# A graph network with neighbour gather and three attention layers: 23 of 25 neighbours gathered, disjoint edge matrices in two layers

## Chip, cores and metric

One core of one Trainium2 chip. The metric is the device time of one execution of the program, in microseconds (us); lower is better. The kernel before takes 2549.03 us (median of 3 runs, 2546.05 to 2551.43).

## What is computed

Eight independent graphs (batches) of 1024 nodes with 128 features each go through a neighbour maximum (layer 0) and three graph attention layers; each layer adds to x. Cut to what matters:

```python
# layer 0: x[8,1024,128], adj[8,1024,1024]; S = 25
vals, idx = top_k(where(adj != 0, -arange(N), -inf), S)   # the first 25 neighbours
agg = max over valid neighbours of h[idx]
agg = where(degree <= S, max(agg, 0), agg)
x = x + relu(concat([h, agg]) @ W0 + b0)                  # h = relu(layernorm(x))
# layers 1 and 3 (one head), layer 2 (four heads of 32 columns, with a bias)
wh = relu(layernorm(x)) @ W
e  = leaky_relu(s1[:, None] + s2[None, :], 0.2)           # s1 = wh @ a1, s2 = wh @ a2
p  = softmax(where(adj > 0, e, -9e15), axis=neighbours)
x  = x + elu(p @ wh)   (layer 1)     x = x + p @ wh   (layers 2, 3)
```

## The kernel before

**Attention without exponentials per edge.** Since leaky_relu is linear on either side of zero, an edge is either *steep* (s1 + s2 > 0) or *flat*, and exp(e) is a product of a factor of the row and one of the neighbour. So the kernel needs two sums per node: over its steep edges of f1*wh, and over its flat edges of f2*wh. `edges` holds the steep edges as a 0/1 matrix in bf16, `mask` all edges. `part` holds the columns [f1*wh, f1 | -f2*wh, -f2], 129 + 129 of them in layers 1 and 3, split in three bf16 parts; `npart` holds +f2*wh, f2. A tile is 128 nodes. For each of the 8 tiles of the result (i) and each of the 8 tiles of neighbours (j), TensorE runs three matmuls of `edges` by the 258 columns (L1357) and three of `mask` by the 129 of `npart` (L1362); all edges minus the steep ones are the flat ones. Layer 2 does this for its heads in two groups, with 66 columns, for i from 0 to 15.

Ahead of that, ScalarE writes a rough `edges` (L996), and VectorE takes the minimum with `mask` (L659, `mark_edges`), tile by tile; the first result tile (i = 0) follows it j by j. VectorE also makes the third part (L727) and `npart` (L730). After each pair of tiles ScalarE scales both sums (L1061) and VectorE adds, divides and accumulates (L763 to L805); after layers 1 and 2 it works out the layernorm in two halves of four tiles (`norm`, L465 to L487), each followed by ScalarE's normalized `h` (L937) and TensorE's transposes (L1201).

**The neighbour maximum.** For each node 25 neighbours count. The first FIRST = 21 *rows* come by gather: VectorE makes a list of row numbers per tile (`list_sets`, L526 to L538), from codes by TensorE (`make_codes`, L1175); GpSimd issues FIRST indirect DMAs per tile (`gather`, L444), each with one row per node, in three slots; VectorE takes the maximum over the FIRST rows (`take_maximum`, L552). Ahead of each tile's gather a 1x1 addition (L436) stands on GpSimd, in a loop over batches 1 to 7. The remaining NP = S - FIRST = 4 neighbours of each node are *selected*: VectorE makes a 0/1 matrix (`pick`, L583), TensorE multiplies 24 times with 512 columns (`unit`, L1186), VectorE folds the result into `aggT` (`fold`, L592, L595). There are NU = 8 units per batch, 4 per half (512 nodes). The gathered maxima are turned by TensorE (L1201 with `agg`) and joined in `join` (L603); then `sage` (L1214) multiplies with W0.

**Order.** All is written by hand in each engine's program. `turn(b)` runs layers 0 to 3 of batch b, and beside them the neighbour work of batch b+1, and, for the tiles numbered 8 and 9 (the first two), of b+2. Tables name the place: the key is (layer, i), i = -1 stands ahead of the layer, and the value is the tile or unit: MAXIMA, LISTS, CODES, ONE_HOTS (picks), UNIT_MAXIMA (folds), RANKS (which neighbour of a node each one is, L1161), NEAR, TURNS (transposes of adj). In `beside`, VectorE does fold, pick, near, maximum and list in this order, and then waits for the sums of an odd i. TensorE's `make_codes(t)` waits until the list of tile t-1 is done, since both use `ps_code`. Turns 0 to 5 are a loop; turn 6 has no work for b+2, turn 7 none for other batches.

## Time and profile before

| | before |
|---|---|
| median of 3 runs | 2549.03 us |
| the profiled execution | 2545.59 us, span 2543.7 us |
| TensorE, VectorE, ScalarE, GpSimd busy | 70%, 64%, 42%, 55% of the span |
| mean granted TensorE clock | 0.834 of full speed |
| starts of the wh matmuls of layer 1 in turns 1 to 5 | 600.02, 891.72, 1188.47, 1482.29, 1778.96 us |

The profile was taken in an execution of 2545.59 us; the span is from its first instruction to its last. Busy shares are means over stages with different limits, so the stages are read one by one. A turn is a little under 300 us; the turn looked at below is that of batch 3, whose layer 1 begins at 1188 us.

### The profile page before, as it was taken

Reading aid. Unit: us, or ns where it says so; the run is one execution under the profiler, and the core shown is the slowest. Engines: PE = TensorE matmul, PEld = TensorE weight load, DVE = VectorE, ACT = ScalarE, POOL = GpSimd, SP = SyncE. Lnnn points to the kernel's source line nnn. Section 1 sums busy time; section 2 is a strip of 40 time slices with the busy share of each in tenths; the row PEclk is TensorE's granted clock in tenths of the full one; section 3 lists DMA queues with packets and bytes.
Section 4 is the critical chain, followed back from the end, with each engine's and each line's share of the span. In section 5 each row is a group of like instructions: output and inputs, shape, how many; then the busy total and the mean of one; then the engine's idle time right before and its main releaser. Section 6 shows DMA issues by size and latency. Waiting matters only on the chain.

```text
span 2543.7 us, 52213 instructions
## 1 busy us (share of the span) xinstructions
PE 1792.1 (70%) x20391; PEld 1364.9 (54%) x20437; DVE 1628.1 (64%) x3861; ACT 1056.3 (42%) x2129; POOL 1399.7 (55%) x1423
## 2 busy tenths in 40 slices
PE   1315677786877785786877967687857868778766
PEld 1212454664664653655655745656636646556565
DVE  5355577656687467755686467864787566874573
ACT  1320336434373244544264243642455343632473
POOL 3777677526766367545675267563675366760000
PEclk7557788887988888987888979887989979888888
DMA  4555222213222222113221132122221222210000
GB/s 165 179 180 145 81 71 66 47 40 83 72 51 60 65 67 65 39 55 78 69 56 47 49 76 68 46 62 65 67 66 40 49 82 61 48 47 15 1 3 9
DMA packets 100885, 167.51 MB, mean 66 GB/s; under 512 B 25234, under 2 KB 66836, under 8 KB 98580
## 3 DMA queue, kind: packets, MB, share of 16 engines
q0 software_dynamic: 43008, 88.17, 14.8%
q1 hardware_dynamic: 57620, 75.84, 8.8%
q8 instruction: 171, 2.80, 0.4%
q14 instruction: 86, 0.70, 0.1%
HBM read 138.74 MB, written 25.17 MB: 64 GB/s over the span
## 4 chain that ended last, share of the span: by engine, by line
PE 47%; DVE 31%; ACT 11%; issue 8%; DMA 2%; SPq 1%; DVEq 0%; ACTq 0%
PE ps_acc L1357 16%; PE ps_acc L1362 8%; PE ps_s L1186 6%; PE ps_s L1161 5%; ACT edges L996 5%; DVE agg L552 4%; DVE edges L659 3%; PE ps_acc L1301 3%; DVE top L532 3%; PE ps_x L1269 2%; DVE cols L702 2%; PE ps_x L1201 2%; DVE codes L535 2%; ACT cols L1061 2%; DMA adj_in<-in_adj_dram 2%
## 5 line engine op out<-in xcount | busy, mean ns | idle before, releaser
L444 POOL DMA_INDIRECT gathered<-h_table,index x1344 | 1379.8, 1027 | 442.9 <-issue 390.0
L1357 PE MATMUL ps_acc<-part,edges 128*128 128x66 bf16 (+1 forms) x9216 | 839.2, 226 | 150.1 <-DVE edges L659 139.8
L1357 PEld LDWEIGHTS ps_acc<-part,edges 128*128 128x128 bf16 x9216 | 540.8, 101 | 191.6 <-DVE edges L659 96.2
L1362 PE MATMUL ps_acc<-npart,mask 128*128 128x129 bf16 (+1 forms) x6144 | 625.7, 213 | 0.0
L1362 PEld LDWEIGHTS ps_acc<-npart,mask 128*128 128x128 bf16 x6144 | 437.7, 101 | 30.9
L1061 ACT ACTIVATE cols<-ps_acc,t_neg 128x33 f32<-128x33 f32 (+1 forms) x384 | 129.7, 347 | 753.6 <-PE ps_acc L1362 752.9
L1186 PE MATMUL ps_s<-edges,h_part 128*128 128x512 bf16 x1305 | 321.9, 409 | 123.5 <-DVE edges L583 120.9
L552 DVE TENSOR_REDUCE agg<-gathered 128x128 f32<-128x2688 f32 x64 | 305.0, 4765 | 0.0
L1186 PEld LDWEIGHTS ps_s<-edges,h_part 128*128 128x128 bf16 x1344 | 137.5, 104 | 297.6 <-issue 114.1
L996 ACT ACTIVATE edges<-ps_x,s_steep 128x1024 bf16<-128x1024 f32 x224 | 236.1, 1122 | 83.5 <-PE ps_x L1269 46.4
L436 POOL TENSOR_TENSOR idle<-idle 1x1 f32<-1x1 f32 x64 | 17.3, 271 | 450.7 <-DVE index L538 450.0
L659 DVE TENSOR_TENSOR edges<-edges,mask 128x1024 bf16<-128x1024 bf16 x352 | 228.0, 690 | 52.7 <-ACT edges L996 50.3
L763 DVE TENSOR_TENSOR cols<-cols 128x258 f32<-128x258 f32 (+1 forms) x128 | 46.0, 360 | 227.2 <-ACT cols L1061 226.5
L1201 PE MATMUL ps_x<-ident,h 128*128 128x128 f32 x256 | 78.2, 381 | 143.1 <-ACT h L937 140.7
L1161 PE MATMUL ps_s<-near,minus_one 128*128 128x256 bf16 x896 | 147.4, 299 | 41.5 <-ACT ranks L969 41.5
L954 ACT ACTIVATE near<-ps_mask 128x1024 bf16<-128x1024 bf16 x64 | 65.9, 1029 | 248.8 <-PE ps_mask L1149 244.5
L622 DVE TENSOR_SCALAR mask<-ranks 128x2048 bf16<-128x2048 f16 x32 | 22.4, 707 | 209.9 <-ACT cols L1061 209.9
L937 ACT ACTIVATE h<-xc,shift,rstd 128x128 f32<-128x128 f32 x192 | 78.9, 485 | 152.7 <-DVE shift L487 152.7
L996 ACT ACTIVATE edges<-ps_s,s_steep 128x1024 bf16<-128x1024 f32 x128 | 137.7, 1207 | 0.0
L1201 PEld LDWEIGHTS ps_x<-ident,h 128*128 128x128 f32 x256 | 39.4, 164 | 181.7 <-ACT h L937 140.9
L1061 ACT ACTIVATE cols<-ps_acc,t_pos 128x33 f32<-128x33 f32 (+1 forms) x384 | 129.2, 347 | 0.0
L1161 PEld LDWEIGHTS ps_s<-near,minus_one 128*128 128x128 bf16 x896 | 93.8, 107 | 60.7 <-issue 43.7
(138 smaller groups left out, 2311.2 us busy)
## 6 DMA issues: line engine op xcount, KB each, us to landing
...
```

What stands on the lines that cost most here:

```text
L444: nc.gpsimd.indirect_dma_start(out=gathered[:, t % SLOTS, k * C:(k + 1) * C], out_offset=None, in_=rows, in_offset=bass.IndirectOffsetOnAx ...
L532: step(nc.vector.max(out=top[:, 8 * r:8 * r + 8], in_=codes[:, :]))
L552: nc.vector.tensor_reduce(agg[:, t, :], gathered[:, t % SLOTS, :].rearrange("p (k c) -> p c k", k=FIRST), AX.X, ALU.max).then_inc(gather_f ...
L659: ins = nc.vector.tensor_tensor(edges[:, g, t, :], edges[:, g, t, :], mask[:, t, :], ALU.min)
L937: nc.scalar.activation(dst[:, t, :], src[:, t, :], ACT.Relu, bias=shift[:, k, t:t + 1], scale=rstd[:, k, t:t + 1]).then_inc(h_ready, 1)
L996: nc.scalar.activation(edges[:, g, t, :], s1_row(k).rearrange("p a n -> p (a n)"), ACT.Relu, bias=s2_steep[:, at:at + 1], scale=STEEP).the ...
L1061: ins = nc.scalar.activation(halves[:, i % 4, s, g * D1:(g + 1) * D1], acc[:, g, s, :], ACT.Copy, scale=e[:, at:at + 1])
L1161: ins = nc.tensor.matmul(ps_s[:, r % 2, j % 2 * 2 * P:(j % 2 + 1) * 2 * P].rearrange("p (t n) -> p t n", t=2), minus_one[:, 0:1].to_broadc ...
L1186: ins = nc.tensor.matmul(unit_out[u], h0_part[:, k, j, :], one_hots[half][:, u % 2, j, :], start=(j == k == 0), stop=(j == T - 1 and k == 2))
L1201: ins = nc.tensor.transpose(ps_x[:, half, t % 4 * P:(t % 4 + 1) * P], src[:, t, :], ident[:, :])
L1357: nc.tensor.matmul(acc[:, g * 2 * D1:(g + 1) * 2 * D1], edges[:, g0 + g, j, t * P:(t + 1) * P], part[:, k, at:at + 2 * D1], start=(j == g ...
L1362: ins = nc.tensor.matmul(acc_v[:, :, 1, :], mask[:, j, t * P:(t + 1) * P], npart[:, k, at:at + HG * D1].rearrange("p (h d) -> p h d", h=HG ...
```

## The change

- FIRST is 23, so NP is 2 and NU is 4: 23 gathered rows per tile, 4 units per batch, 2 per half. Units 0 and 1 stand in layer 2, units 2 and 3 in layer 3; `UNITS` and the picks and folds in other places are gone.
- In layers 1 and 3 `split_edges` takes the place of `mark_edges`: after the minimum with `mask`, a second VectorE operation writes `mask - edges` to `edges[:, 2]`, the flat edges. `part` holds +f2*wh, `npart` is not made, and each (i, j) takes six matmuls of 129 columns.
- `agg` holds four tiles. The first half of the gathered maxima is turned at (2, 10) and joined at (2, 13). The last maximum (tile 7), the turning and the joining of the second half stand in the next turn, between the layernorms of the two halves of layer 0; `sage` is split by halves likewise.
- The tables place maxima, lists, codes and ranks at other points.
- The 1x1 addition ahead of each gather is gone, and GpSimd's loop over batches is written out.
- The layernorm statistics of the whole input share the room of `cols`.

```diff
-FIRST = 21
+FIRST = 23
-    AGG_TURNS = (5, 7)
+    AGG_TURN = (2, 10)
+    AGG_JOIN = (2, 13)
-        (1, 3): (4, (0, 1)), (1, 4): (4, (2, 3)), (2, 9): (6, (0, 1)), (2, 10): (6, (2, 3)),
+        (1, 3): (4, (0, 1)), (1, 4): (4, (2, 3)), (2, 8): (6, (0, 1)), (2, 9): (6, (2, 3)),
-    NEAR = {(1, 5): (4, 5), (2, 11): (6, 7), (3, 6): (8, 9)}
-    CODES = {(1, 0): 2, (1, 1): 3, (1, 6): 4, (1, 7): 5, (2, 12): 6, (2, 13): 7, (3, 7): 8}
-    LISTS = {(1, 0): 2, (1, 2): 3, (1, 6): 4, (2, -1): 5, (2, 12): 6, (2, 14): 7, (3, 7): 8}
-    MAXIMA = {(1, 0): 0, (1, 3): 1, (2, -1): 2, (2, 0): 3, (2, 8): 4, (2, 14): 5, (3, 0): 6, (3, 5): 7}
-    UNITS = {(3, 0): 6, (3, 2): 7}
-    ONE_HOTS = {(1, 4): 2, (1, 6): 3, (2, 12): 4, (2, 14): 5, (3, 0): 7}
-    UNIT_MAXIMA = {(1, 0): 0, (1, 2): 1, (2, -1): 2, (3, 0): 5, (3, 2): 6, (3, 4): 7}
+    NEAR = {(1, 5): (4, 5), (2, 10): (6, 7), (3, 6): (8, 9)}
+    CODES = {(1, 0): 2, (1, 1): 3, (1, 6): 4, (2, -1): 5, (2, 12): 6, (2, 15): 7, (3, 7): 8}
+    LISTS = {(1, 0): 2, (1, 2): 3, (1, 6): 4, (2, -1): 5, (2, 12): 6, (2, 15): 7, (3, 7): 8}
+    MAXIMA = {(1, 0): 0, (1, 7): 1, (2, 0): 2, (2, 7): 3, (3, 0): 4, (3, 1): 5, (3, 7): 6}
+    ONE_HOTS = {(1, 4): 0, (1, 6): 1, (2, 11): 2, (2, 13): 3}
+    UNIT_MAXIMA = {(2, -1): 0, (3, 0): 3}
...
-                nc.gpsimd.tensor_tensor(idle[:, 1:2], idle[:, 0:1], idle[:, 0:1], ALU.add)\
-                  .then_inc(idle_done, 1)
-                pool.wait_ge(gather_free, 1)
                 pool.wait_ge(gather_free, b * T + t + (t < 2))
-                pool.wait_ge(idle_done, b * T + t + 1)
...
-            with pool.Fori(1, B) as b:
+            for b in range(1, B):
...
+                def split_edges(tiles):
+                    for t in tiles:
+                        dve.wait_ge(rough_ready, b * NR + rough_count(G0[layer], t))
+                        nc.vector.tensor_tensor(edges[:, 0, t, :], edges[:, 0, t, :], mask[:, t, :], ALU.min)\
+                          .then_inc(steep_marked, 1)
+                        dve.wait_ge(steep_marked, b * (2 * T) + (layer == 3) * T + t + 1)
+                        nc.vector.tensor_tensor(edges[:, 2, t, :], mask[:, t, :], edges[:, 0, t, :], ALU.subtract)\
+                          .then_inc(edges_ready, 1)
...
-                    for u in (0, 1):
-                        pick(b + 1, u)
                 if more and layer == 3:
                     fold(b + 1, NP)
-                    pick(b + 1, NP + 2)
...
+                    if layer != 2:
+                        ins.then_inc(nparts_ready, 1)
+                        split_edges(range(c * TC, (c + 1) * TC))
+                        continue
...
+                    if half:
+                        take_maximum(b, T - 1)
+                        join(b, 1)
                     dve.wait_ge(sage_ps, 2 * b + half + 1)
...
+            def turn_agg(b, half):
+                pe.wait_ge(gather_free, b * T + (half + 1) * (T // 2) + 2)
+                first = isinstance(b, int) and b == 0
+                pe.wait_ge(turned_sb, b * 8 + 2 if half else 1 if first else (b - 1) * 8 + 6)
+                for t in range(4 * half, 4 * half + 4):
+                    ins = nc.tensor.transpose(ps_x[:, half, t % 4 * P:(t % 4 + 1) * P], agg[:, t % 4, :], ident[:, :])
+                ins.then_inc(agg_ps, 1)
...
+                        if layer != 2:
+                            for k in range(3):
+                                for side in range(2):
+                                    at = j * WJ + side * D1
+                                    ins = nc.tensor.matmul(acc[:, side * D1:(side + 1) * D1],
+                                                           edges[:, 2 * side, j, t * P:(t + 1) * P],
+                                                           part[:, k, at:at + D1], start=(j == k == side == 0),
+                                                           stop=(j == T - 1 and k == 2), skip_group_check=True)
+                            continue
```

**VectorE at the start of a turn.** Before, the two halves of layer 0 follow each other (the rows between are one half's layernorm):

```order
L820 SCALAR_TENSOR_TENSOR xc<-ps_s,x_next 128x512 [waits rows_stored0,sage_ps]
L465 BN_STATS stats<-xc 128x6 [waits sage_used]
...
L487 SCALAR_TENSOR_TENSOR shift<-meanvar,rstd 128x4 [waits chain_done]
L817 REGISTER_ALU
L820 SCALAR_TENSOR_TENSOR xc<-ps_s,x_next 128x512 [waits rows_stored1,sage_ps]
```

In the changed kernel (L835 is the former L820, L481 the former L487):

```order
L481 SCALAR_TENSOR_TENSOR shift<-meanvar,rstd 128x4 [waits chain_done]
L551 ISA [waits agg_ps]
L552 TENSOR_REDUCE agg<-gathered 128x128 [waits gather_done1]
L601 ISA
L602 REGISTER_ALU [waits unit_used]
L603 TENSOR_TENSOR aggT<-aggT,ps_x 128x512 [waits agg_ps]
L835 SCALAR_TENSOR_TENSOR xc<-ps_s,x_next 128x512 [waits rows_stored1,sage_ps]
```

A maximum and a join now stand between the halves, and between these two TensorE's transposes, whose end `agg_ps` counts.

**VectorE ahead of layer 1's tiles.** Before, two picks, and per half of the tiles the third part, `npart` and four minima:

```order
L583 TENSOR_SCALAR edges<-ranks 128x4096 [waits rank_kept] x2
L727 TENSOR_TENSOR part<-cols,part 128x1032 [waits rest_ready,mid_ready]
L730 TENSOR_SCALAR npart<-part 128x3x516 [waits chain_done]
L657 ISA
L659 TENSOR_TENSOR edges<-edges,mask 128x1024 [waits rough_ready]
```

In the changed kernel no picks, no `npart`, and two operations per tile (four such pairs per half):

```order
L734 TENSOR_TENSOR part<-cols,part 128x1032 [waits rest_ready,mid_ready]
L655 ISA
L656 TENSOR_TENSOR edges<-edges,mask 128x1024 [waits rough_ready]
L658 REGISTER_ALU
L659 TENSOR_TENSOR edges<-mask,edges 128x1024 [waits steep_marked]
```

The second of each pair waits for the first, and TensorE's first tile waits for the second (`edges_ready`).

**TensorE, one tile of neighbours in layers 1 and 3.** Before:

```order
L1357 MATMUL ps_acc<-part,edges 128x258 x3
L1362 MATMUL ps_acc<-npart,mask 128x129 x3
```

In the changed kernel one result tile (eight tiles of neighbours) reads:

```order
L1372 MATMUL ps_acc<-part,edges 128x129 x48
```

## Rows read from the trace of the kernel before

**Rows 1.** The page: the chain that ended last, by engine.
```profile
PE 47%; DVE 31%; ACT 11%; issue 8%; DMA 2%; SPq 1%; DVEq 0%; ACTq 0%
```
**Rows 2.** Windows (busy us of PE, PEld, DVE, ACT, POOL; granted clock; DMA): turn 3.
```profile
1187.00:1481.00 294.00, 221.49 (x2550) 169.81 (x2555) 196.93 (x458) 128.83 (x259) 175.69 (x177) 0.86 0.23 60
```
**Rows 3.** Timeline of TensorE, layer 1 (start, duration, instructions, idle before).
```profile
1226.41 0.49 PE L1357 MATMUL ps_acc<-part,edges 128*128 128x258 bf16 x3
1226.74 0.33 PE L1362 MATMUL ps_acc<-npart,mask 128*128 128x129 bf16 x3
1226.91 0.49 PE L1357 MATMUL ps_acc<-part,edges 128*128 128x258 bf16 x3
...
1229.91 0.61 PE L1149 MATMUL ps_mask<-ident_bf,adj_bf 128*128 128x128 bf16 x8
1230.36 0.49 PE L1357 MATMUL ps_acc<-part,edges 128*128 128x258 bf16 x3
...
1263.46 0.53 PE L1362 MATMUL ps_acc<-npart,mask 128*128 128x129 bf16 x3
```
**Rows 4.** Timeline of TensorE: where it waits in layers 1 and 3.
```profile
1225.24 0.35 PE L1175 MATMUL ps_small<-quad_bits,near 128*128 128x32 bf16 x8 [1.04 <-DVE index L538]
...
1261.77 0.38 PE L1175 MATMUL ps_small<-quad_bits,near 128*128 128x32 bf16 x8 [7.10 <-DVE index L538]
...
1412.27 5.13 PE L1186 MATMUL ps_s<-edges,h_part 128*128 128x512 bf16 x23
...
1429.62 0.28 PE L1161 MATMUL ps_s<-near,before 128*128 128x256 bf16 x1 [3.32 <-DVE aggT L595]
```
**Rows 5.** Timeline of VectorE, from layer 1's edges to list 2.
```profile
1205.33 2.36 DVE L583 TENSOR_SCALAR edges<-ranks 128x4096 bf16<-128x4096 f16 x2
1207.61 1.21 DVE L727 TENSOR_TENSOR part<-cols,part 128x1032 bf16<-128x1032 f32 x1
...
1209.48 2.54 DVE L659 TENSOR_TENSOR edges<-edges,mask 128x1024 bf16<-128x1024 bf16 x4
1211.94 1.22 DVE L727 TENSOR_TENSOR part<-cols,part 128x1032 bf16<-128x1032 f32 x1
...
1216.87 4.74 DVE L552 TENSOR_REDUCE agg<-gathered 128x128 f32<-128x2688 f32 x1
1221.53 0.41 DVE L526 SCALAR_TENSOR_TENSOR codes<-ps_small,code_base 128x256 f32<-128x256 f32 x1
```
**Rows 6.** Timelines at the start of the turn: VectorE, TensorE, ScalarE.
```profile
1175.05 0.69 DVE L820 SCALAR_TENSOR_TENSOR xc<-ps_s,x_next 128x512 f32<-128x512 f32 x1 [3.01 <-issue]
1179.64 0.69 DVE L820 SCALAR_TENSOR_TENSOR xc<-ps_s,x_next 128x512 f32<-128x512 f32 x1
...
1180.21 1.63 PE L1201 MATMUL ps_x<-ident,h 128*128 128x128 f32 x4 [8.03 <-ACT h L937]
...
1185.05 1.63 PE L1201 MATMUL ps_x<-ident,h 128*128 128x128 f32 x4 [1.07 <-ACT h L937]
...
1173.22 1.05 ACT L946 ACTIVATE adj_bf<-adj_in 128x1024 bf16<-128x1024 int32 x1
```
**Rows 7.** Timelines: the ends of layers 1 and 2 (VectorE, ScalarE), and layer 3's last sums.
```profile
1285.89 1.32 DVE L670 TENSOR_TENSOR wh<-wh,b_all 128x1120 f32<-128x1120 f32 x1
...
1371.76 0.29 DVE L763 TENSOR_TENSOR cols<-cols 128x132 f32<-128x132 f32 x1
...
1276.94 1.65 ACT L937 ACTIVATE h<-xc,shift,rstd 128x128 f32<-128x128 f32 x4 [3.66 <-DVE shift L487]
...
1459.64 0.69 DVE L622 TENSOR_SCALAR mask<-ranks 128x2048 bf16<-128x2048 f16 x1 [6.98 <-ACT cols L1061]
```
**Rows 8.** Groups of GpSimd's instructions from 600 to 2070 us.
```profile
L444 POOL DMA_INDIRECT gathered<-h_table,index x840 | 863.7, 1028 | 274.8 <-issue 243.8 <-POOL idle L436 29.5 <-DVE agg L552 1.6
L436 POOL TENSOR_TENSOR idle<-idle 1x1 f32<-1x1 f32 x40 | 9.8, 244 | 322.4 <-DVE index L538 322.0
```
**Rows 9.** Timeline of GpSimd: the first gather.
```profile
38.58 1.11 POOL L444 DMA_INDIRECT gathered<-h_table,index  x1 [0.91 <-POOL idle L436]
```

More of the change, by code:

```diff
@@ L748, in attention @@
                         beside(b, layer, i, more2)
-                        if layer == 3 and i == T - 1:
+                        if (layer, i) == AGG_JOIN:
                             join(b + 1, 0)
@@ L920, in _ @@
             list_sets(1, 0)
-            take_maximum(0, 7)
-            for half in range(2):
-                join(0, half)
+            take_maximum(0, 6)
             list_sets(1, 1)
@@ L1226, in sage_h, with sage_agg @@
                     sage_part(0, t, hT, stop=False)
[L1228 to L1234 removed]
+            def sage_agg(b, half):
+                if half:
+                    turn_agg(b, 1)
+                pe.wait_ge(agg_sb, 2 * b + half + 1)
+                for t in range(4 * half, 4 * half + 4):
+                    ins = sage_part(1, t, aggT, stop=(t % 4 == 3))
+                ins.then_inc(sage_ps, 1)
             def beside(b, layer, i, more2):
[L1238 to L1242 removed]
                 if (layer, i) in CODES:
@@ L1274, in attention @@
                 for half in range(2):
-                    turn_features(b, layer + 1, half, h, b * (3 * T) + (B + layer - 1) * T)
+                    if more and layer == 3 and not half:
+                        pe.wait_ge(agg_sb, 2 * b + 3)
+                    turn_features(b, layer, half, h, b * (3 * T) + (B + layer - 1) * T)
                     if more and not half:
@@ L1331, in attention @@
                         turn_early(b + 1, H0_TURNS.index(i))
-                    if more and layer == 3 and i in AGG_TURNS:
-                        turn_early(b + 1, 2 + AGG_TURNS.index(i))
+                    if more and (layer, i) == AGG_TURN:
+                        turn_agg(b + 1, 0)
                     if more and layer == 3 and i == T - 1:
@@ L1374, in turn @@
             def turn(b, more, more2):
[L1375 removed]
+                sage_agg(b, 1)
                 for layer in (1, 2, 3):
```

127 lines of the change are left out of this document (59 added, 68 removed).

## The prediction

> **What bounds the kernel now.** I read the page first: the chain that ended last is made of TensorE (47%) and VectorE (31%) by turns [rows 1]. Then the window of a turn [rows 2]: of 294 us TensorE is busy 221, VectorE 197 and GpSimd 176. No engine is full, so no share tells what the change is worth; the engines wait for each other, and the stages have to be walked through. In the timelines I looked for three things: what a result tile costs on TensorE [rows 3], where TensorE waits for VectorE's side work [rows 4], and where VectorE is late [rows 7]. In layers 1 and 3 TensorE sets the pace between waits; at the layers' ends it is VectorE, with maxima (4.7 us) and lists in front of the last sums.
>
> The sum is made against the profiled execution, 2545.6 us (span 2543.7), 3.4 us below the median of the runs.
>
> **TensorE's terms.** One (i, j) takes 0.50 us (1226.41 to 1226.91), so a result tile takes 8 x 0.50 = 4.0 us. Its three matmuls of 129 columns take 0.17 us (1226.74 to 1226.91), 57 ns each, at the full clock; 48 of them make 2.7 us, 1.3 less per tile, 14 tiles per turn without the two first ones. At the lower level of the clock, where the row of three at 1263.46 reads 0.53 us instead of 0.33, 48 take about 5.2 us [rows 3]. The new stream changes its weights at each 129 columns, while in the row every second group has a wide matmul to load under; nearer to it are the transposes, eight matmuls of 128 columns with eight different weights in 0.45 us (1229.91 to 1230.36), 56 ns each. I take 57.
> The Trainium skill speaks against this step: "TensorE: Matmul & The Clock Gate", section "Back-to-back issue gap", gives about 81 ns per matmul for a sustained stream of weight loads and matmuls of 128 columns. By that figure a tile would take 3.9 us by estimate, and the split would gain next to nothing.
> Four units of 24 matmuls go per turn, 5.13 us each [rows 4]. Two of them (layer 3, i = 0 and 2) stand between result tiles with waits around them (the 3.32 us wait at 1429.62 for a fold goes with them).
>
> **VectorE's terms.** Picks are 1.14 us each (2.28 from 1205.33 to 1207.61), folds 0.6. A minimum costs 0.61 us from start to start (four in 2.46), the second operation of the same shape the same, plus about 0.12 because it waits for the first to end: 1.34 per tile. A half of the tiles then takes 1.14 + 4 x 1.34 = 6.5 us, against 4.33 now (1207.61 to about 1211.94), so the edges are ready 4.3 us later per layer, less the picks: 2.0 later in layer 1 and 2.8 later in layer 3. A maximum grows from 4.66 us (1216.87 to 1221.53) by 23/21 to 5.1; a list takes 3.6 (1221.53 to the release at 1225.24) [rows 4, 5].
>
> **The turn, stage by stage** (times of turn 3 in the rows, each shift against the stage before it):
> 1. *Start of the turn: +12.3.* Now the halves' transposes begin 4.84 us apart [rows 6]. In the changed kernel VectorE does half 0 (4.6), a maximum (5.1), then waits for four transposes (1.3 with its signals), joins (0.7), and TensorE's half of sage (2.0) ends at 14 us. Queued behind the latter are TensorE's adjacency transposes (1.0); ScalarE needs them for its copy and cast (1.9) ahead of half 0's `h`. So half 0's transposes begin 17.5 us after VectorE's first operation, not 5.2 (1175.05 to 1180.21). In turn 7, without adjacency work, it is +9.4.
> 2. *Layer 1: -5.3.* Edges are ready at 1218.3 in the row's time, and TensorE, with no unit in front, ends its first tile right behind them, 5 us early. It gets nothing for it: `make_codes` of tile 3 at (1, 1) waits for list 2, which now comes after the edges and a longer maximum, at 1227.1 (1225.24 now). TensorE idles 8 us, and after an idle time of 7.10 us the trace has the lower clock for about 5 us [rows 3, 4], so tile 1 costs 2 us more. The later tiles are 1.3 us shorter and the 7.10 us wait for list 4 at (1, 7) is gone, so TensorE ends near 1254. Now VectorE bounds: half norm, pick, list 4 (to 1259.4), maximum 1 (to 1264.5), last sums and norm (7.2), to 1271.6 instead of 1276.9.
> 3. *Into layer 2: -1.8.* Now maximum and list stand ahead of the layer, and its first operation (L670) comes 9.0 us after `h` [rows 7]. With the list alone, wh and TensorE's spreads come last, 1.8 us sooner.
> 4. *End of layer 2: -6.0.* TensorE's wait for list 6 goes. On VectorE maximum 5 and one fewer operation ahead of the last sums are gone, but list 7 stays, so they start at 1365.7 instead of 1371.8, bound by VectorE again [rows 7].
> 5. *Layer 3: -17.1.* Edges +2.8, two maxima (10.2) at i = 0 and 1, which TensorE's five tiles of lead take in; units -10.3, the wait -3.3, tiles -1.3 x 7 less the slow clock after the edges (2.5). TensorE is done near 1442; its last sums meet list 8, which ends at 1443. The turn ends 17.1 us sooner than after 1459.64 [rows 7]. Turn 6, without lists: -13.5.
> The clock ahead of wh is a term of its own: TensorE's wait for half 1's `h` grows ahead of layer 2 and shrinks ahead of layer 3; I take 0.
>
> A full turn: 12.3 - 5.3 - 1.8 - 6.0 - 17.1 = -17.9 us, 276 in place of 294. All turns: six times -30.2 for stages 2 to 5, -26.6 for turn 6, six times 12.3, 9.4 at the start of turn 7, and in turn 7's two layers 2 x (4.3 - 7 x 1.3) = -9.6: -134.2 us.
>
> **Before turn 0: 0.** Four units and their picks go (20 us), but tile 7's gather now stands before half 1, and GpSimd, busy from the first gather on [rows 9], ends its eight tiles of 23 (30.4 us each, below) at 38.6 + 8 x 30.4 = 282 at best, and the half's transposes come where they were. From -3 to +8.
>
> **GpSimd: 0.** One DMA costs 1.028 us and 0.29 of issue (243.8 over 840), 1.32 us, so 23 take 30.4 and eight tiles 243 per turn, plus a few us; under 276. The addition costs 1.1 us per tile with its wait [rows 8]. The tightest gather is tile 7: it can begin when maximum 4 is done at (3, 0), 42 us before the next turn wants it, and takes 33; 9 us are left. Written out or looped, I expect the same issue gap; below that nothing to gain, since GpSimd waits 8 us per tile for lists (322.4 over 40).
> The skill, in "GPSIMD Engine Reference", section "Key points", says GpSimd shares its SBUF interfaces with VectorE's instructions of two SBUF inputs, as the new subtractions are. That would slow the gathers, not the path.
>
> **Rivals.**
> - *Weight loads bound the narrow matmuls* at 81 ns or so. Per tile 1.2 us come back: +5.6 in layer 1, +8 in layer 3 per turn, +17 in turn 7: 2522 us. Against: the transposes' 56 ns.
> - *VectorE's side work holds more than I see*: each maximum is a block of 5 us in which lists and sums stand. If stages 2, 4 and 5 lose one more maximum's length, 15 us per turn less 5 of slack: 2485. For: VectorE is the last in three of my five stages.
> - *The start of the turn is hidden better*, and TensorE stays at the full clock after (1, 1): -6 per turn: 2365.
> - *GpSimd becomes the bound, and it is slower.* If the written-out DMAs had to be fetched and cost 1.65 us each instead of 1.32, 184 of them take 304 us, 10 more than a turn now: 2615. It decides from 1.60 us. Against: the first batch is written out already, and its first DMA takes 1.11 us [rows 9], no more than others.
> - *TensorE's clock stays at the lower level in layers 1 and 3*, since its tiles leave it idle more: +2.4 us for 14 tiles, less 6 of slack: 28 per turn, 2607, slower too. It decides when two tiles in three run slow. Against: the clock returned after each wait.
> - That the change does not do what it says: the order shows 48 narrow matmuls per tile and four units. Nil.
>
> **Numbers.** The forecast has 0.69, weight loads 0.06, side work 0.13, the better start 0.06, GpSimd 0.03, the clock 0.03. Predicted is 2545.6 - 134.2 = 2411 us; the medians may lie 3 higher, which is inside the range. Low end: the third rival's part, 2372. High end: 8 for the start and 7 per turn of missed waits, 2470. Outside remain weight loads, slower ends, and most of the side work: about 2 in 10. A measurement tells 0.2% (5 us) from no change. All cases but GpSimd and the clock are faster by more: 0.94; within 0.2%: 0.01; slower: 0.05.
>
> **What would show it.** Narrow matmuls 57 ns apart (L1372); turns of 276 us; half 0's transposes 17 us after L835; a wait of some 8 us for the list at (1, 1); none at (1, 7); the last sums of layers 1 and 2 waiting for VectorE, not ScalarE; DMA issue at 1.3 us with idle left on GpSimd. Turns over 285 us with narrow matmuls at 57 ns would mean that I missed a wait; matmuls at 80 ns, the first rival.

## The result, and the profile after

The changed kernel takes 2446.8 us (median of 4 runs, 2441.1 to 2448.5) against 2550.2 for the kernel before on the same chip: a ratio of 0.9593 [0.9573, 0.9613]. The gain is 103.5 us where I had forecast 134; the time lies in the range, in its upper half. The profiled execution took 2447.0 us, its span is 2445.3.

The page of the changed kernel, its chain and three groups of instructions (busy time, mean ns of one, idle time before and what ended it):

```profile
PE 35%; DVE 35%; issue 12%; ACT 12%; DMA 3%; POOL 2%; SPq 1%; DVEq 0%; ACTq 0%; POOLq 0%
...
L438 POOL DMA_INDIRECT gathered<-h_table,index x1472 | 1498.8, 1018 | 729.3 <-issue 439.2
...
L552 DVE TENSOR_REDUCE agg<-gathered 128x128 f32<-128x2944 f32 x64 | 330.3, 5172 | 8.2 <-DMA gathered<-h_table,index 8.2
...
L1187 PE MATMUL ps_small<-quad_bits,near 128*128 128x32 bf16 x512 | 23.5, 182 | 186.5 <-DVE index L533 128.3
```

TensorE's share of the chain fell from 47% to 35%, and VectorE's rose from 31% to 35% [rows 1]. The turn of the same batch as in [rows 2], in the windows of the changed kernel (here cut at the first operation of a turn, there at its first product of wh):

```profile
1127.00:1406.50 279.50, 187.90 (x2453) 151.62 (x2457) 202.66 (x460) 128.71 (x258) 184.89 (x185) 0.78 0.31 67
```

TensorE is busy 188 us instead of 221, and its granted clock (the share of full speed that it was allowed, the third number from the end of the line) is 0.78 instead of 0.86; VectorE and GpSimd have more to do than before. The turn is 279.5 us long, not 276.

To see where the rest went, I cut every turn at five events that both traces show: VectorE's first operation of the turn (L820 before, L835 after), TensorE's first product of wh in each layer (L1301, L1318), and VectorE's `top_row` in layer 2 (L679, L688). "Start" runs from the first operation of the turn to layer 1's first product of wh, "layer 1" from there to layer 2's, "into 2" on to `top_row`, "end of 2" (nearly all of layer 2) on to layer 3's first product, and "layer 3" on to the next turn's first operation. Means of turns 1 to 5, in us; "wh at 0" is the first product of wh of turn 0, and the last column is turn 7, up to the end of VectorE's last operation:

| kernel | wh at 0 | start | layer 1 | into 2 | end of 2 | layer 3 | turn | turn 7 |
|---|---|---|---|---|---|---|---|---|
| before | 305.5 | 11.4 | 92.7 | 9.1 | 91.3 | 89.3 | 293.9 | 208.5 |
| after | 314.0 | 23.4 | 86.9 | 8.7 | 87.9 | 71.6 | 278.3 | 217.0 |

Summed over all turns, against the terms of the prediction:

| term | forecast | measured |
|---|---|---|
| before turn 0 | 0 | +8.6 |
| start, turns 1 to 6 | +73.8 | +71.2 |
| start, turn 7 | +9.4 | +14.3 |
| layer 1, turns 0 to 6 | -37.1 | -40.3 |
| into layer 2 | -12.6 | -3.2 |
| end of layer 2 | -42.0 | -25.0 |
| layer 3 | -116.1 | -118.4 |
| layers of turn 7 | -9.6 | -5.8 |
| sum | -134.2 | -98.6 (spans: -98.4) |

The two large terms, the start of turns 1 to 6 and layer 3, are right within 4%. The six smaller ones are off by more. Five of the eight came out worse, by 43.7 us in all, and three better, by 8.1, which leaves the 35.6 us that are missing; 17.0 of the loss stand in one term, the end of layer 2.

**What held.** The start of turn 4, by VectorE's first operation and TensorE's transposes of half 0, in their timelines:

```profile
1406.54 0.69 DVE L835 SCALAR_TENSOR_TENSOR xc<-ps_s,x_next 128x512 f32<-128x512 f32 x1 [3.12 <-issue]
```

```profile
1423.74 1.63 PE L1211 MATMUL ps_x<-ident,h 128*128 128x128 f32 x4 [2.52 <-ACT h L949]
```

The transposes begin 17.2 us after the first operation, where I had 17.5. TensorE's timeline in layer 1 of the changed kernel's turn 3 (start, duration, instructions, idle before):

```profile
1191.06 0.37 PE L1187 MATMUL ps_small<-quad_bits,near 128*128 128x32 bf16 x8 [7.75 <-DVE index L533]
...
1192.09 3.75 PE L1372 MATMUL ps_acc<-part,edges 128*128 128x129 bf16 x48
1195.68 0.61 PE L1161 MATMUL ps_mask<-ident_bf,adj_bf 128*128 128x128 bf16 x8
...
1205.60 5.71 PE L1372 MATMUL ps_acc<-part,edges 128*128 128x129 bf16 x96
1211.15 0.35 PE L1187 MATMUL ps_small<-quad_bits,near 128*128 128x32 bf16 x8
...
1222.77 0.38 PE L1187 MATMUL ps_small<-quad_bits,near 128*128 128x32 bf16 x8 [5.26 <-DVE index L533]
```

96 narrow matmuls take 5.55 us from start to start, 57.8 ns each, where I took 57. The wait for list 2 at (1, 1) is 7.75 us (forecast 8), and the tile behind it, partly at the lower clock, takes 3.59 us, 0.8 more than the 2.78 of the others (I had 2 more). The Trainium skill's figure of about 81 ns ("TensorE: Matmul & The Clock Gate", section "Back-to-back issue gap") would by estimate have made the row of 96 last 7.8 us; the measurement decides, and the rival that rested on it is out.

VectorE's timeline of the same layer, from the edges on:

```profile
1169.42 1.23 DVE L734 TENSOR_TENSOR part<-cols,part 128x1032 bf16<-128x1032 f32 x1
1170.57 0.69 DVE L656 TENSOR_TENSOR edges<-edges,mask 128x1024 bf16<-128x1024 bf16 x1
1171.29 0.69 DVE L659 TENSOR_TENSOR edges<-mask,edges 128x1024 bf16<-128x1024 bf16 x1
1171.90 0.69 DVE L656 TENSOR_TENSOR edges<-edges,mask 128x1024 bf16<-128x1024 bf16 x1
...
1175.89 1.23 DVE L734 TENSOR_TENSOR part<-cols,part 128x1032 bf16<-128x1032 f32 x1
...
1196.54 0.43 DVE L775 TENSOR_TENSOR cols<-cols 128x258 f32<-128x258 f32 x1 [5.62 <-ACT cols L1073]
...
1212.01 0.45 DVE L775 TENSOR_TENSOR cols<-cols 128x258 f32<-128x258 f32 x1 [3.64 <-ACT cols L1073]
...
1222.38 0.24 DVE L533 TENSOR_SCALAR index<-top,first_row 128x24 uint32<-128x24 f32 x1
1222.53 5.13 DVE L552 TENSOR_REDUCE agg<-gathered 128x128 f32<-128x2944 f32 x1
1227.59 0.42 DVE L775 TENSOR_TENSOR cols<-cols 128x258 f32<-128x258 f32 x1
```

A split costs 1.33 us per tile (1170.57 to 1171.90) and 6.47 per half, as forecast. The end is the row that I foretold: list 4, maximum 1 (5.1 us), and only then the last sums, although TensorE ended its last tile 10 us earlier. There is no wait of TensorE at (1, 7) in front of the last tile; it waits behind its last tile instead, for list 4 (1222.77).

**What did not: the end of layer 2.** TensorE's timeline there:

```profile
1294.33 0.39 PE L1173 MATMUL ps_s<-near,before 128*128 128x256 bf16 x1 [3.43 <-ACT edges L1008]
...
1296.43 0.54 PE L1380 MATMUL ps_acc<-part,edges 128*128 128x66 bf16 x6
...
1302.92 0.34 PE L1380 MATMUL ps_acc<-part,edges 128*128 128x66 bf16 x6
```

The ranks of pair 6 have been moved from (2, 9) to (2, 8). They write the PSUM that still holds layer 2's last spread of s1, so the change adds a wait for ScalarE's last rough edges (the `rough_ready` line in `beside`). I had the line in the diff and gave it no price: TensorE stands 3.43 us, and then runs six-matmul groups at 0.54 us instead of 0.34 for some 5 us.

**Into layer 2.** What stands between wh and `top_row`, in the timeline of the changed kernel:

```profile
1235.33 1.63 PE L1211 MATMUL ps_x<-ident,h 128*128 128x128 f32 x4 [4.09 <-ACT h L949]
1236.75 4.84 PE L1318 MATMUL ps_acc<-wr,hT 128*128 128x140 f32 x16
1241.38 2.00 PE L1283 MATMUL ps_x<-hT,wr 128*128 128x512 f32 x4
```

and in that of the kernel before:

```profile
1278.82 0.74 PE L1301 MATMUL ps_acc<-wr,hT 128*128 128x140 f32 x4
1279.83 2.51 PE L1301 MATMUL ps_acc<-wr,hT 128*128 128x140 f32 x12 [0.27 <-ACT wh L1017]
1282.18 1.88 PE L1269 MATMUL ps_x<-hT,wr 128*128 128x512 f32 x4
```

The last row of each is the spread, the products that lay one row of s1 over all partitions. From the first product to the first spread it is 3.36 us before and 4.63 after. The windows of the two stretches, of the kernel before and of the changed one, show why:

```profile
1277.40:1287.80 10.40, 7.84 (x29) 4.16 (x29) 9.86 (x15) 3.95 (x14) 7.64 (x9) 1.00 0.26 52
```

```profile
1235.30:1245.20 9.90, 9.87 (x29) 6.25 (x29) 4.95 (x14) 5.52 (x14) 7.69 (x8) 0.68 0.22 52
```

The granted clock is 1.00 before (2.4 GHz) and 0.68 after, at its lower level (1.2 GHz) for the first part: behind a wait of 4.09 us for half 1's `h`. I had named this term and taken 0 for it; run 5 tests it.

**The two ends of the run.** The start of turn 7: VectorE, then GpSimd, in their timelines:

```profile
2225.54 0.68 DVE L835 SCALAR_TENSOR_TENSOR xc<-ps_s,x_next 128x512 f32<-128x512 f32 x1
...
2235.17 5.07 DVE L552 TENSOR_REDUCE agg<-gathered 128x128 f32<-128x2944 f32 x1 [4.91 <-DMA gathered<-h_table,index]
```

```profile
2202.53 0.94 POOL L438 DMA_INDIRECT gathered<-h_table,index  x1 [22.48 <-DVE agg L552]
```

The gather of tile 7 begins when maximum 4 is done and takes 32.6 us. My slack of 9 us was read from a full turn. Turn 6 has no lists in layer 3, so VectorE wants the gather sooner, and waits 4.91 us. Turn 0 has the same wait (3.27 us; the two together are the 8.2 of the page), which is where "before turn 0: 0" went: half 0 starts 6.7 us sooner than before, but then the new start of the turn costs its 11.9 and the wait 3.3 on top.

### The profile page after: what moved, and what is told of

The parts are those of the page before. It is cut to its first block, busy times and chain, and to the rows that moved or that the text cites. A ratio compares the mean times of both kernels' runs of the same rounds, so it can differ in the third digit from the quotient of the medians.

```text
span 2445.3 us, 50653 instructions
## 1 busy us (share of the span) xinstructions
PE 1518.8 (62%) x19639; PEld 1210.1 (49%) x19669; DVE 1669.2 (68%) x3877; ACT 1057.8 (43%) x2129; POOL 1501.3 (61%) x1486
## 3 DMA queue, kind: packets, MB, share of 16 engines
q0 software_dynamic: 47104, 96.56, 21.6%
## 4 chain that ended last, share of the span: by engine, by line
PE 35%; DVE 35%; issue 12%; ACT 12%; DMA 3%; POOL 2%; SPq 1%; DVEq 0%; ACTq 0%; POOLq 0%
PE ps_acc L1372 10%; ACT edges L1008 5%; PE ps_s L1173 5%; DVE agg L552 5%; PE ps_acc L1318 4%; PE ps_acc L1380 4%; DVE edges L656 3%; PE ps_x L1283 3%; DVE top L527 2%; DVE part L734 2%; PE ps_x L1211 2%; DMA adj_in<-in_adj_dram 2%; DVE edges L668 2%; DVE codes L530 2%; PE ps_acc L1385 2%
## 5 line engine op out<-in xcount | busy, mean ns | idle before, releaser
L438 POOL DMA_INDIRECT gathered<-h_table,index x1472 | 1498.8, 1018 | 729.3 <-issue 439.2
L1372 PE MATMUL ps_acc<-part,edges 128*128 128x129 bf16 x6144 | 446.4, 236 | 140.4 <-DVE edges L659 140.4
L1372 PEld LDWEIGHTS ps_acc<-part,edges 128*128 128x128 bf16 x6144 | 405.4, 105 | 175.4 <-DVE edges L659 140.0
L1380 PE MATMUL ps_acc<-part,edges 128*128 128x66 bf16 x6144 | 309.6, 198 | 124.6 <-DVE edges L668 115.5
L1380 PEld LDWEIGHTS ps_acc<-part,edges 128*128 128x128 bf16 x6144 | 271.6, 101 | 144.0 <-DVE edges L668 85.8
L552 DVE TENSOR_REDUCE agg<-gathered 128x128 f32<-128x2944 f32 x64 | 330.3, 5172 | 8.2 <-DMA gathered<-h_table,index 8.2
L1385 PE MATMUL ps_acc<-npart,mask 128*128 128x66 bf16 x3072 | 272.6, 200 | 0.0
L668 DVE TENSOR_TENSOR edges<-edges,mask 128x1024 bf16<-128x1024 bf16 x224 | 147.0, 690 | 49.2 <-ACT edges L1008 46.8
L1385 PEld LDWEIGHTS ps_acc<-npart,mask 128*128 128x128 bf16 x3072 | 169.9, 101 | 0.0
L1198 PE MATMUL ps_s<-edges,h_part 128*128 128x512 bf16 x553 | 142.5, 421 | 35.0 <-DVE edges L583 31.6
L949 ACT ACTIVATE h<-xc,shift,rstd 128x128 f32<-128x128 f32 x192 | 78.8, 483 | 116.1 <-DVE shift L481 116.1
L1318 PE MATMUL ps_acc<-wr,hT 128*128 128x131 f32 (+1 forms) x384 | 111.7, 455 | 7.4 <-ACT wh L1029 7.3
```

The costliest lines, as they stand in the source:

```text
L438: nc.gpsimd.indirect_dma_start(out=gathered[:, t % SLOTS, k * C:(k + 1) * C], out_offset=None, in_=rows, in_offset=bass.IndirectOffsetOnAx ...
L552: nc.vector.tensor_reduce(agg[:, t % (T // 2), :], gathered[:, t % SLOTS, :].rearrange("p (k c) -> p c k", k=FIRST), AX.X, ALU.max).then_i ...
L668: ins = nc.vector.tensor_tensor(edges[:, g, t, :], edges[:, g, t, :], mask[:, t, :], ALU.min)
L1198: ins = nc.tensor.matmul(unit_out[u], h0_part[:, k, j, :], one_hots[half][:, u % 2, j, :], start=(j == k == 0), stop=(j == T - 1 and k == 2))
L1318: nc.tensor.matmul(o, hT[:, t * P:(t + 1) * P], wr[layer][:, :], start=True, stop=True)\
L1372: ins = nc.tensor.matmul(acc[:, side * D1:(side + 1) * D1], edges[:, 2 * side, j, t * P:(t + 1) * P], part[:, k, at:at + D1], start=(j == ...
```

## The experiments

All ratios are to the kernel before on the same chip; the changed kernel has 0.9593. 0.001 is 2.55 us.

**1. One rank step later** (`e_ranks`)
```diff
-        (1, 3): (4, (0, 1)), (1, 4): (4, (2, 3)), (2, 8): (6, (0, 1)), (2, 9): (6, (2, 3)),
+        (1, 3): (4, (0, 1)), (1, 4): (4, (2, 3)), (2, 9): (6, (0, 1)), (2, 10): (6, (2, 3)),
-    NEAR = {(1, 5): (4, 5), (2, 10): (6, 7), (3, 6): (8, 9)}
+    NEAR = {(1, 5): (4, 5), (2, 11): (6, 7), (3, 6): (8, 9)}
```


> The changed kernel with the first ranks of tile pair 6 put back from (2, 8) to (2, 9) (and the second from (2, 9) to (2, 10), the marks from (2, 10) to (2, 11)). In the changed kernel TensorE stands 3.43 us at (2, 8) for ScalarE's rough edges (1290.9 to 1294.3 in turn 3), and its next 5 us run at the lower clock. Theory A (this new wait took the gain forecast for the end of layer 2): wait and slow clock go, TensorE ends layer 2 some 4 us sooner, the end of layer 2 comes about 3 us sooner per turn, 7 turns: 2425 us. Theory B (VectorE's lists 6 and 7 in front of the last sums set the end whatever TensorE does): 2446 us, within 4.

2418.9 us, ratio 0.9521 [0.948, 0.9561]. The end of layer 2 takes 84.3 us instead of 87.9. Its TensorE timeline, at the ranks:

```profile
1279.02 0.35 PE L1380 MATMUL ps_acc<-part,edges 128*128 128x66 bf16 x6 [0.56 <-DVE edges L668]
1279.37 0.28 PE L1173 MATMUL ps_s<-near,before 128*128 128x256 bf16 x1
```

No wait for ScalarE, and the full clock behind it. Theory A holds, and theory B, that VectorE's lists set this end whatever TensorE does, is out. 91.3 less the 6.0 of my forecast is 85.3: the term was right but for the new wait.

**2. Maximum 7 in front of half 0** (`e_start`)
```diff
                 for half in range(2):
...
-                    if half:
+                    if not half:
                         take_maximum(b, T - 1)
                         join(b, 1)
```


> The changed kernel with maximum 7 and its join in front of half 0's operation at the start of a turn, not between the halves. Theory A (the start costs what I forecast, because TensorE and ScalarE have half 1's sage and the adjacency in front of half 0's h): in turns 1 to 6 the wh of layer 1 begins 6.7 us sooner after the last list of the turn; in turns 0 and 7 the gather of tile 7 is late (3.27 and 4.91 us of waiting), and there the start gets 3 us longer: 2447 - 6 x 6.7 + 6 = 2413 us. Theory B (gather 7 is only just there when it is wanted, in every turn): VectorE waits for the DMA in front of half 0, and the time is 2447 or more.

2421.7 us, 0.9538 [0.9495, 0.9582]. The start falls from 23.4 to 11.8 us and layer 3's stage (to the next turn's first operation) grows from 71.6 to 78.2: 4.9 us less per turn, where A had 6.7. Turn 6's layer 3 and the start of turn 7 together get 2.9 us longer, as foretold; turn 0's first product of wh, which I expected 3 us later, comes 5.1 us sooner (308.9 for 314.0). The interval of the ratio overlaps a little with that of the changed kernel (0.9573 to 0.9613), but the stages agree in all of the turns 1 to 5, and A holds in kind. So of the 11.9 us that the new start costs, some 5 come from the place: TensorE's second half of sage and the adjacency stand in front of half 0's `h`. The rest, the maximum with its transposes and join, is paid at either place.

**3. Maximum 0 behind list 2** (`e_max0`), and **4. maximum 1 at (1, 4)** (`e_max1`)
```diff
-    MAXIMA = {(1, 0): 0, (1, 7): 1, (2, 0): 2, (2, 7): 3, (3, 0): 4, (3, 1): 5, (3, 7): 6}
+    MAXIMA = {(1, 1): 0, (1, 7): 1, (2, 0): 2, (2, 7): 3, (3, 0): 4, (3, 1): 5, (3, 7): 6}
```
```diff
-    MAXIMA = {(1, 0): 0, (1, 7): 1, (2, 0): 2, (2, 7): 3, (3, 0): 4, (3, 1): 5, (3, 7): 6}
+    MAXIMA = {(1, 0): 0, (1, 4): 1, (2, 0): 2, (2, 7): 3, (3, 0): 4, (3, 1): 5, (3, 7): 6}
```


> The changed kernel with maximum 0 moved from (1, 0) to (1, 1), so that list 2 stands in front of it. TensorE waits 7.75 us at (1, 1) for list 2. Theory A (the wait at (1, 1) sets the pace of layer 1): the wait falls to some 2.7 us, VectorE's later waits for sums (5.62, 1.43 and 3.64 us) take the maximum in, and layer 1 ends 5 us sooner: 2447 - 7 x 5 = 2412 us. Theory B (as my prediction has it, VectorE bounds the end of layer 1 with list 4 and maximum 1, and the early wait is given back later): 2447 us, within 5.

> The changed kernel with maximum 1 moved from (1, 7) to (1, 4). Its gather is there by then, and VectorE waits in that stretch (5.62, 1.43 and 3.64 us in turn 3). Theory A (as the prediction's stage 2 has it, VectorE bounds the end of layer 1 with list 4, maximum 1 and the last sums in a row): layer 1 ends up to 5 us sooner, 7 turns: 2412 us, ratio 0.946. Theory B (TensorE bounds the end, and the early wait at (1, 1), which the maximum would only lengthen through tile 3's sums, is what counts): ratio 0.957 or more.

Maximum 0: 2416.8 us, 0.9509 [0.9468, 0.955], layer 1 83.1 us instead of 86.9. Maximum 1: 2403.1 us, 0.94 [0.9373, 0.9426], layer 1 82.6 us. Both theories A hold, and theory B of `e_max0`, which I had drawn from my own prediction, is out. TensorE's wait for list 2 falls from 7.75 to 2.75 us, in its timeline of `e_max0`:

```profile
1173.59 0.37 PE L1187 MATMUL ps_small<-quad_bits,near 128*128 128x32 bf16 x8 [2.75 <-DVE index L533]
```

VectorE alone does not bound the layer: it waits 5.62, 1.43 and 3.64 us for sums in it. The path goes from VectorE's list 2 over TensorE's tiles to VectorE's list 4, maximum 1 and last sums, and a block that leaves this path for one of VectorE's waits shortens the layer, at either end. So my sentence that TensorE "gets nothing" for its early tile was a choice of the order, not a limit. Maximum 1 gave more than its 5 us: with it the wait for half 1's `h` goes, and the stage into layer 2 falls from 8.7 to 7.1 us.

**5. Fillers ahead of layers 2 and 3** (`e_warm2`)
```diff
                 elif s:
                     pe.wait_ge(turned_sb, b * 8 + 2 * (s - 1) + half + 1)
+                if s >= 2 and half:
+                    for _ in range(28):
+                        nc.tensor.transpose(ps_x[:, 1, 0:P], ident[:, :], ident[:, :])
```


> The changed kernel with 28 transposes of the identity, whose results nobody reads, in TensorE's waits for half 1's h ahead of layers 2 and 3 (4.09 and 4.72 us in turn 3). Behind the first the products of wh of layer 2 take 4.63 us to the first spread; in the kernel before, without that wait, 3.36. Theory A (the lower clock after this wait is what the change pays there; the prediction took 0 for it): half 1's transposes, wh and the spreads run at the full clock, and layer 2's first operations come 1.3 us sooner after wh begins, layer 3's the same: 2.6 x 7 = 18 us, ratio 0.952. Theory B (ScalarE's copies of wh and VectorE set the pace behind the transposes): 0.958 to 0.960.

2427.8 us, 0.9494 [0.947, 0.9518]. The stage into layer 2 takes 7.10 us in five of its seven turns. Its TensorE timeline:

```profile
1219.51 3.22 PE L1210 MATMUL ps_x<-ident 128*128 128x128 f32 x28
1223.80 1.48 PE L1214 MATMUL ps_x<-ident,h 128*128 128x128 f32 x4 [1.07 <-ACT h L949]
1225.13 0.74 PE L1321 MATMUL ps_acc<-wr,hT 128*128 128x140 f32 x4
1226.15 3.40 PE L1321 MATMUL ps_acc<-wr,hT 128*128 128x140 f32 x12 [0.28 <-ACT wh L1029]
```

The windows from half 1's transposes on:

```profile
1223.80:1233.40 9.60, 9.14 (x29) 5.30 (x29) 4.92 (x14) 5.52 (x14) 7.61 (x7) 0.82 0.18 48
```

The first matmuls run as before the change; late in the row the lower clock is back, and the granted clock of the stretch is 0.82 instead of 0.68. Theory A holds: useless work in the wait makes the kernel faster, and what it takes away is the lower clock. With the wait filled, the stage is 2.0 us under that of before in those five turns, for my forecast of 1.8.

**6. Fillers at the start of the turn** (`e_warm`)
```diff
+                if half:
+                    for _ in range(100):
+                        nc.tensor.transpose(ps_x[:, 1, 0:P], ident[:, :], ident[:, :])
                 pe.wait_ge(gather_free, b * T + (half + 1) * (T // 2) + 2)
```
(This last line, the wait for maximum 7, stood first in the function and now stands behind the fillers.)

> The changed kernel with 100 transposes of the identity on TensorE, whose results nobody reads, in its wait for maximum 7 at the start of a turn (17.5 us in turn 4, after which the granted clock is at the lower level for the start of the turn). Theory A (part of the start's cost is the slow clock after that wait): sage's half takes 1.0 instead of 2.07 us, half 0's and 1's transposes 0.6 instead of 1.1, the products of wh and the spreads likewise, and the first operation of layer 1 comes 3 to 5 us sooner: 21 to 40 us under the changed kernel, ratio 0.944 to 0.951. Theory B (VectorE and ScalarE set the start alone, and TensorE's steps there hide): the ratio stays at 0.959.

2440.6 us, 0.957 [0.9532, 0.9609]: not told apart from the changed kernel. The start is 21.3 to 21.8 us in three of the turns 1 to 5 and 23.4 to 23.8 in two, 1.0 less in the mean. The timeline of TensorE in turn 3, one of the two:

```profile
1134.73 0.60 PE L1228 MATMUL ps_x<-ident,agg 128*128 128x128 f32 x4
1136.11 1.16 PE L1233 MATMUL ps_s<-w_sb,aggT 128*128 128x128 f32 x8 [0.78 <-DVE aggT L603]
...
1140.23 1.63 PE L1211 MATMUL ps_x<-ident,h 128*128 128x128 f32 x4 [2.52 <-ACT h L949]
```

Sage's half takes 1.16 instead of 2.07 us, but behind ScalarE's 2.52 us the transposes of half 0 are slow again (1.63). Theory A's first two steps came about, but not its 3 to 5 us per turn: the whole interval of the ratio lies above its 0.951. Theory B's 0.959 lies inside.

**7. The split alone in the kernel before** (`e_split`), and **8. the changed kernel without it** (`e_nosplit`). The edit of the first, in its core (the second takes the same lines out):
```diff
+                    if layer != 2:
+                        ins.then_inc(nparts_ready, 1)
+                        split_edges(range(c * TC, (c + 1) * TC))
+                        continue
...
+                        if layer != 2:
+                            for k in range(3):
+                                for side in range(2):
...
+                            continue
```


> The kernel before with one part of the change alone: in layers 1 and 3 the edges are split into two disjoint matrices and TensorE runs 48 matmuls of 129 columns per tile; 21 rows gathered, units and all orders as before. Theory A (the terms as forecast: 1.3 us less for 7 tiles, 4.3 us more for the edges, nothing else in the way): 4.8 us per layer, 9.6 per turn, 77 in all: 2473 us. Theory B (VectorE's blocks stand in the way, as in turn 7 of the changed kernel, where the two layers gained 1.6 and 4.0 us): 5.6 per turn, 45 in all: 2505 us. Rival of the prediction (weight loads bound narrow matmuls): 2550 or slower; its spacing is now measured at 57.8 ns, so it is out.

> The changed kernel without its split: in layers 1 and 3 the edges are marked by one minimum per tile and the matmuls are the wide ones with the mask's, as before; 23 rows, two units per half and all orders stay. Theory A (the split is worth what the forecast's terms say wherever TensorE sets the pace, which in the new order is layer 3, and nothing in layer 1, where the wait at (1, 1) and VectorE's end take it): layer 3 gets 5 us longer and layer 1 stays within 1: 7 turns x 5 + 7 for turn 7, about 42 us over the changed kernel, a ratio to the kernel before of 0.976. Theory B (the whole gain is the fewer units and the order): the ratio stays at 0.959 to 0.963.

Alone: 2511.5 us, 0.9886 [0.9843, 0.993]. Taken out: 2473.7 us, 0.9708 [0.9668, 0.9748]. Either way the split is worth 0.0115, 29 us: less than 77 by its bare terms (theory A of `e_split`) and less than the 45 of theory B. With the old order layer 1 gains nothing (92.8 for 92.7 us) and layer 3 gains 7.1, while layer 2's two stages lose 2.5; TensorE's timeline of `e_split` shows where layer 1's gain stays:

```profile
1219.33 0.37 PE L1191 MATMUL ps_small<-quad_bits,near 128*128 128x32 bf16 x8 [7.64 <-DVE index L539]
...
1252.28 0.37 PE L1191 MATMUL ps_small<-quad_bits,near 128*128 128x32 bf16 x8 [8.75 <-DVE index L539]
```

These are the two waits for lists, 1.04 and 7.10 us in [rows 4], now 7.64 and 8.75. With the new order I had put the gain in the wrong layer: without the split layer 1 is 3.1 us longer and layer 3 only 1.5. Neither theory of `e_nosplit` held as written. Why layer 1 profits though VectorE ends it, the traces show. In turn 3 of `e_nosplit`, whose first product of wh begins at 1158.74 (at 1150.53 in the changed kernel), TensorE's wait for list 2 and VectorE's wait for the third pair of sums are:

```profile
1196.00 0.38 PE L1182 MATMUL ps_small<-quad_bits,near 128*128 128x32 bf16 x8 [7.59 <-DVE index L533]
```

```profile
1224.02 0.43 DVE L770 TENSOR_TENSOR cols<-cols 128x258 f32<-128x258 f32 x1 [6.23 <-ACT cols L1068]
```

Without the split list 2 is done 3.3 us sooner after the first product of wh (37.3 us for 40.5), since the edges are, but the sums come 3.8 us later (65.3 for 61.5), since TensorE's longer tiles lie on the path between the two.

**9. GpSimd's loop back** (`e_loop`)
```diff
-            for b in range(1, B):
+            with pool.Fori(1, B) as b:
                 for t in range(T):
                     gather(b, t, table)
...
                 pool.wait_ge(index_ready, b * T + t + 1)
+                nc.gpsimd.tensor_tensor(idle[:, 1:2], idle[:, 0:1], idle[:, 0:1], ALU.add)\
+                  .then_inc(idle_done, 1)
```


> The changed kernel with GpSimd's gathers of elements 1 to 7 in a loop again, and the idle addition ahead of each tile. Theory A (as predicted, the form of the loop is worth nothing, since GpSimd waits for VectorE): within 3 us of the changed kernel, ratio 0.959, with the idle time of issue per DMA unchanged at 0.30 us. Theory B (the loop and the addition cost about 1 us per tile on GpSimd, and the gathers of tile 7 are late by as much at each start): 5 us or more over it.

2448.9 us, 0.9603 [0.9564, 0.9643], no difference that can be measured. The groups of GpSimd:

```profile
L447 POOL DMA_INDIRECT gathered<-h_table,index x1472 | 1499.1, 1018 | 619.2 <-issue 429.1 <-DVE agg L561 147.3 <-POOL idle L441 42.8
L441 POOL TENSOR_TENSOR idle<-idle 1x1 f32<-1x1 f32 x64 | 19.3, 301 | 91.7 <-DVE index L542 90.8
```

Issue is 0.29 us per DMA looped and 0.30 written out; the addition and its wait cost 62 us of GpSimd's time in all, which it had to spare.

**10. to 12. The moves together.** `e_all` is edits 1, 2 and 3; `e_all2` has edit 4 besides; `e_all3` has 20 fillers ahead of layer 3 alone.
```diff
+    MAXIMA = {(1, 1): 0, (1, 4): 1, (2, 0): 2, (2, 7): 3, (3, 0): 4, (3, 1): 5, (3, 7): 6}
...
+                if s == 3 and half:
+                    for _ in range(20):
+                        nc.tensor.transpose(ps_x[:, 1, 0:P], ident[:, :], ident[:, :])
```


> The changed kernel with the three moves of the first runs at once: ranks of pair 6 one step later, maximum 7 in front of half 0, maximum 0 behind list 2. Alone they gave 3.7 us per turn at the end of layer 2, 5.8 at the start of the turn and 4.3 in layer 1. Theory A (the three lie in different stages and add up): 13.8 us x 7 = 97, less 3 for the late gathers in turns 0 and 7: ratio 0.922. Theory B (GpSimd, whose gathers then have 263 us per turn for 184 x 1.25 = 230 us, becomes late for maxima 3 and 7): VectorE waits for the DMA in several places, ratio 0.935 or more.

> The three moves at once and maximum 1 at (1, 4) besides, maximum 0 at (1, 1). Theory A (the two maxima leave layer 1's path one after the other; VectorE still has idle time in it): another 3 to 5 us per turn against the three moves, ratio 0.914 to 0.919. Theory B (VectorE is full in layer 1 once maximum 0 has moved, or the gathers bound: 184 x 1.25 = 230 us in turns of 261): ratio 0.925 or more.

> The kernel of the four moves with 20 transposes of the identity, whose results nobody reads, in TensorE's wait for half 1's h ahead of layer 3 alone (2.95 us in turn 4 of the four moves; ahead of layer 2 there is no such wait any more). Behind it the products of wh take 4.46 us to the first spread, at the lower clock. Theory A (the lower clock there lies on the path): layer 3's first operations come 1.3 us sooner in seven turns, 9 us in all, ratio 0.910. Theory B (the maxima at (3, 0) and (3, 1) and VectorE's last sums take it in): ratio 0.913.

| kernel | us | ratio | start | layer 1 | into 2 | end of 2 | layer 3 | turn |
|---|---|---|---|---|---|---|---|---|
| `e_all` | 2363.3 | 0.9272 [0.9234, 0.9309] | 11.8 | 82.9 | 8.7 | 84.5 | 78.4 | 266.3 |
| `e_all2` | 2335.6 | 0.9133 [0.9108, 0.9158] | 11.8 | 79.2 | 7.1 | 85.2 | 78.9 | 262.2 |
| `e_all3` | 2315.7 | 0.9075 [0.9052, 0.9098] | 11.8 | 78.3 | 7.1 | 85.2 | 76.3 | 258.8 |

The moves add up, since they lie in different stages: the turn is 12.1 us shorter than in the changed kernel, and singly they gave 4.2, 4.8 and 3.5. The two maxima in layer 1 add up too (86.9 to 79.2). The ratio of `e_all` is a little above theory A's 0.922. In `e_all` VectorE waits 17.1 us for gathers in the whole run, in turns 0 and 7, so theory B of the gathers did not come to pass at 266 us. `e_all3` is the fastest of all: 3.4 us per turn under `e_all2`, more than theory A's 1.3. The windows of half 1's transposes, wh and spread in layer 3, of `e_all2` and of `e_all3`:

```profile
1268.00:1277.00 9.00, 8.68 (x25) 5.46 (x25) 0.42 (x3) 4.06 (x13) 6.87 (x8) 0.62 0.46 112
```

```profile
1253.40:1260.00 6.60, 5.81 (x25) 3.32 (x25) 0.24 (x2) 3.59 (x12) 5.08 (x6) 1.00 0.49 135
```

The granted clock goes from 0.62 to 1.00. The stage gets 2.6 us shorter: not only wh, but transposes and spread are on the path. That layer 1 gained 0.9 as well I can't explain; in turn 3 some 0.3 of it lie in the spreads at its start (2.43 us for 2.72), the rest further on.

## Why the prediction was right, and where not

- *TensorE's terms*: right. 57.8 ns, 2.78 us per tile, units 5.13. The transposes at 56 ns were the right neighbour for the row that the trace of before did not have.
- *VectorE's terms*: right, 6.47 us per half, 5.17 for a maximum (I had 5.1).
- *Step 1, the start of the turn*: right, +11.9 for +12.3, and so is its row of steps (17.2 us to half 0's transposes for 17.5); run 2 takes some 5 us of it back by the order alone. *Turn 7* was short by 4.9 us: the slack of gather 7 was taken from a turn with lists, and the last turn but one has none in layer 3.
- *Step 2, layer 1*: right in size and order (-5.8 for -5.3, with the wait of 7.75 us). Run 4 confirms that VectorE's maximum 1 stands in the path at the end. "It gets nothing for it", of TensorE's early tile, held for this order only: run 3 takes 3.8 us from the layer by its early wait.
- *Step 3, into layer 2*: failed. I said that wh and the spreads "come last, 1.8 us sooner", with the clock taken as 0. They do come last, but behind a new wait, at the lower clock: -0.5. Run 5 gives the 1.8 back.
- *Step 4, the end of layer 2*: failed, -3.6 for -6.0 per turn. "TensorE's wait for list 6 goes" is true; the wait for the rough edges at (2, 8) takes its place. Run 1 shows it.
- *Step 5, layer 3*: right, -17.2 us in turn 3 for -17.1; list 8 ends 63.9 us after the layer's first product of wh, where I had 64.4. The share of the split in it is 1.5 us by run 8, where my terms (edges, shorter tiles, slow clock) come to 2.3.
- *Before turn 0*: failed by 8.6 us, over the +8 that I had set as its upper bound. I counted GpSimd's eight tiles as if nothing held them up; the slots did (waits of 3.7, 2.8 and 6.9 us in its timeline), and the wait of 3.27 us for the last gather came on top.
- *Turn 7's layers* gained 5.8, not 9.6; `e_split`'s turn 7, of the same order as before, gained 6.2. So this is the split's own size where no side work stands: some 3 us per layer, not 4.8. In layer 1 the difference is the clock (2.3 us), a term that I had in layer 3 (2.5 us) and left out here. In `e_split`'s turn 7, the timeline behind layer 1's last edges and the windows of its first 5 us:

```profile
2342.18 22.06 PE L1374 MATMUL ps_acc<-part,edges 128*128 128x129 bf16 x342 [0.49 <-DVE edges L660]
```

```profile
2342.10:2347.10 5.00, 4.92 (x49) 4.93 (x50) 0.02 (x1) 0.63 (x2) 0.00 (x0) 0.53 0.00 0
```

At 57.8 ns the 342 matmuls would take 19.8 us, not 22.1: while TensorE waited for each tile's edges its granted clock was 0.50 (2332 to 2342), the lower level, and it stayed there for most of the 5 us behind them. In the kernel before the granted clock reads 1.00 from the last edges on (2367.2 to 2396).
- *GpSimd*: right on the path, 1.32 us per DMA (1498.8 and 439.2 over 1472) and no loss from the subtractions: one DMA takes 1018 ns, before 1028. The Trainium skill has GpSimd share its SBUF interfaces with VectorE's two-input instructions ("GPSIMD Engine Reference", section "Key points"); this mean shows no slowing by it. The DMA engines' time for the gathers' packets rose from 14.8% to 21.6% of their span for 9.5% more bytes; with the split alone (`e_split`) it is 15.5%, so little of that comes with the subtractions; where the rest comes from is not shown. VectorE waited for gathers in turns 0 and 7 alone.
- *The rivals*: weight loads are out by the 57.8 ns, a better hidden start by its +11.9, a slower GpSimd by its 1.32 us per DMA. "VectorE's side work holds more" is not what happened: the loss sits in a wait of TensorE for ScalarE and in the clock. "The clock stays low in layers 1 and 3" is out for the tiles, which ran at the full clock but for the first behind each wait; it is true of the stretches ahead of the tiles, where the granted clock was 0.50 (1416.4 to 1430, the start of turn 4) to 0.68 (1235.3 to 1245.2).
